# Value products moved next to the second score products in the attention loop of a one-core MoE and attention kernel

### What is the reference?

```python
x = x + 0.5 * ffn(layernorm(x), ...)          # 8 experts, top 2, capacity 640
# attention on layernorm(x), b=2, n=2048, H=16, DH=16
q = concatenate([q[:, :, :prefix, :], rope(q[:, :, prefix:, :], sin, cos)], axis=-2)
k = concatenate([k[:, :, :prefix, :], rope(k[:, :, prefix:, :], sin, cos)], axis=-2)
attn = einsum('bhqd,bhkd->bhqk', q, k) * scale
attn = softmax(attn, axis=-1)
out = einsum('bhqk,bhkd->bhqd', attn, v)
x = x + out.transpose(0, 2, 1, 3).reshape(b, n, c) @ w_proj + b_proj
x = x + 0.5 * ffn(layernorm(x), ...)
```

### Which lines change?

On TensorE, the value products of the step before are issued directly behind the second score products. Maxima 2 and 3 both follow them. Until now maximum 2 stood ahead of the value products. No other engine's program is changed.

```diff
                             if real:
                                 scores(x, u, 1, r)
-                            if exists(h):
-                                maxima(h, t, mr, 2, 3)
                             if real and u:
                                 values(x, u - 1, r)
                             elif real and not (isinstance(x, int) and x == 0):
                                 values(x - 1, KT - 1, (r - 1) % CYCLE)
                             if exists(h):
-                                maxima(h, t, mr, 3, 4)
+                                maxima(h, t, mr, 2, 4)
```

### What does the profiler show before the change?

How to read it: one execution, slowest core, us unless ns; L and a number is a source line. 1 busy time by engine, 2 the same in 40 slices (tenths; PEclk the granted TensorE clock), 3 DMA queues, 4 the chain that set the end, 5 groups by cost and what they waited for, 6 DMA issues and landing times. The chain is left out here.

```text
span 2497.1 us, 39367 instructions
## 1 busy us (share of the span) xinstructions
PE 2136.3 (86%) x12753; PEld 1207.3 (48%) x12753; DVE 1956.5 (78%) x3742; ACT 1257.1 (50%) x1333; POOL 517.0 (21%) x484
## 2 busy tenths in 40 slices
PE   4279996787999999999999999999999995649997
PEld 4279995443333333333333333333333324549997
DVE  5466674887899998998998998998999936746665
ACT  2132322210677776776776776776777781223222
POOL 5734343662000000000000000000000003634443
PEclk9999998985899999999999999998999997769999
DMA  7533445232000000000000000000000013414442
GB/s 256 192 103 93 90 111 150 103 130 90 3 33 7 34 31 24 17 31 27 14 31 32 9 34 32 6 35 31 6 34 33 12 39 116 165 53 115 114 95 40
DMA packets 99283, 160.67 MB, mean 64 GB/s; under 512 B 15524, under 2 KB 70116, under 8 KB 95972
## 3 DMA queue, kind: packets, MB, share of 16 engines
q1 hardware_dynamic: 78980, 124.35, 14.7%
q0 software_dynamic: 17664, 27.41, 5.7%
q10 hardware_dynamic: 2464, 6.60, 0.7%
HBM read 94.15 MB, written 67.85 MB: 65 GB/s over the span
## 5 line engine op out<-in xcount | busy, mean ns | idle before, releaser
L1374 DVE TENSOR_REDUCE mx<-pM 128x1 f32<-128x512 f32 x2032 | 1261.8, 682 | 138.8 <-PE pM L968 123.5
L1361 ACT ACTIVATE pt<-pS 128x1024 f32<-128x1024 f32 x1024 | 995.5, 1021 | 448.7 <-PE pS L1299 448.2
L968 PE MATMUL pM<-hk,hq 48*128 48x512 f32 x2032 | 774.4, 465 | 71.5 <-DVE mx L1374 35.6
L968 PEld LDWEIGHTS pM<-hk,hq 48*128 48x128 f32 x2032 | 352.2, 191 | 758.9 <-DVE mx L1374 723.2
L1299 PE MATMUL pS<-hq,hk 50*128 50x512 f32 x2048 | 627.1, 432 | 15.7 <-issue 13.0
L1312 PE MATMUL pOv<-pt,vh 128*32 128x512 f32 x4096 | 558.8, 618 | 0.7 <-ACT pt L1361 0.7
L1299 PEld LDWEIGHTS pS<-hq,hk 50*128 50x128 f32 x2048 | 316.2, 189 | 43.9 <-ACT pt L1361 24.1
L1429 POOL CAST mp<-mx 128x16 fp32r<-128x16 f32 x32 | 6.3, 197 | 1380.5 <-DVE mx L1382 1380.5
L854 ACT ACTIVATE hfe<-pHe,b1ce 128x640 f32<-128x640 f32 x128 | 101.5, 794 | 346.4 <-PE pHe L805 182.3
L1312 PEld LDWEIGHTS pOv<-pt,vh 128*32 128x32 f32 x4096 | 81.2, 108 | 133.4 <-issue 112.4
L577 POOL DMA_INDIRECT slots<-rowsr,destr x128 | 127.6, 997 | 50.4 <-issue 37.1
(11 more groups left out here) (159 smaller groups left out, 2760.0 us busy)
## 6 DMA issues: line engine op xcount, KB each, us to landing
W<-L_ffn_w SPq DMA_DIRECT2D x32, 1024.0 KB, 8.0
qk_parts<-spl SPq DMA_DIRECT2D x32, 512.0 KB, 2.8
XEe<-slots SPq DMA_DIRECT2D x16, 645.0 KB, 4.3
hq<-qk_parts SPq DMA_DIRECT2D x32, 256.0 KB
hk<-qk_parts SPq DMA_DIRECT2D x32, 256.0 KB
attn<-oe SPq DMA_DIRECT2D x64, 128.0 KB
slots<-empty ACTq DMA_DIRECT2D x8, 645.0 KB, 11.7
XR<-L_attn_x SPq DMA_DIRECT2D x8, 512.0 KB, 5.5
```

Source lines behind the costliest of these rows:

```text
L968: return nc.tensor.matmul(bank, q[r:r + QROWS, t * P:(t + 1) * P], k[r:r + QROWS, j * CHUNK:(j + 1) * CHUNK], start=True, stop=True)
L1361: nc.scalar.activation(pt[u % RING][:, g], pS[:, g], ACT.Exp, scale=DH ** -0.5).then_inc(exped, 1)
L1374: nc.vector.tensor_reduce(out=mx4[q][:, s:s + 1], in_=pM[:, bank[s], :], axis=AX.X, op=ALU.max).then_inc(m_reduced, 1)
```

### What were the times without the change?

| | before |
|---|---|
| median of 3 runs | 2501.86 us |
| profiled execution, its own time | 2499.26 us |
| its span in the trace | 2497.1 us |
| PE busy | 2136.3 us (86%) |
| DVE busy | 1956.5 us (78%) |
| ACT busy | 1257.1 us (50%) |
| POOL busy | 517.0 us (21%) |

### Faster or slower?

Change in run time: +15.2%.

| | before | after |
|---|---|---|
| median | 2497.82 us (4 runs, 2486.95 to 2503.55) | 2901.2 us (4 runs, 2861.29 to 2929.45) |
| ratio to before | | 1.152 (95% interval 1.1437 to 1.1603) |
| profiled execution, its own time | 2499.26 us | 2910.73 us |
| its span | 2497.1 us | 2908.6 us |
| mean granted clock of TensorE | 0.934 | 0.798 |

The kernel is slower by 403 us, or 16%, by these medians. The ratio is lower because it leaves out executions over 1.5% above the fastest of their kernel, here 2910.73 us (the profiled one) and 2929.45 us, and so rests on 2861.29 and 2891.67 us, whose mean clocks of 0.821 and 0.807 are low as well. First the regular step at the full clock, from the timeline of the kernel after (start, length, engine, source line). Line 1372 is now the reduce of a maximum, and line 1359 the exponential; the other numbers are as before.

What follows compares the result with a forecast made beforehand. A loop through TensorE and VectorE was taken to bound each step, growing from 2.70 to 2.94 us: 123 us more over 512 steps, some 10 us back at unit ends, giving 2615 us from about 2498, range 2575 to 2660.

Steps and rivals of the forecast that it cites:

- The mechanism at the full clock: Regular attention step: a longer loop through TensorE and VectorE replaces the 2.70 us one, at 2.92 us, taken as 2.94.
- From maximum 1 to the burst: End of the new loop: two score products, the last starting about 0.22 us behind maximum 1, then 0.42 to the burst.
- the one from the step to the total: Whole attention: 0.24 us more in each of 512 steps, 123 us.
- 10 us back: At a unit's end: VectorE's idle time hides part of the work, such as four transposes of 0.83 us; some 10 us.
- the exponentials stay off the path: At the burst: it needs only exponentials that the second score products already waited for, so no time is added.
- The rival outcome: Maximum 1 finds its bank free, only VectorE's 2.48 us a step bind: about 2390 us; chance 0.03 for over 1% faster.

### Why was the prediction wrong?

**The mechanism at the full clock was right.** The prediction said that the change opens the loop of value burst, maximum 3, its reduce and maximum 2 (2.70 us a step), and closes a longer one of value burst, maximum 2, its reduce, maximum 1 of the next step, the second score products and the burst, of 2.92 us, taken as 2.94. In the trace after it is 2.93 us in the regular steps wherever the clock is full. From maximum 1 to the burst it reckoned 0.64 us, and 0.67 were measured.

**The step that failed** is the one from the step to the total: "0.24 us more in each of 512 steps, 123 us". It priced all steps at the full clock and left out a term, the time that the new order spends at the low one. The main cause of the measured loss is that TensorE's clock stayed at 0.50 for 922 us of the attention instead of 134, at 4.58 us a step. Of the 403 us lost by the medians, about 290 are the clock: with two score products of each step issued a second time, in time that TensorE spent waiting, the kernel took 2609.8 us instead of 2901.2. The other 116 us or so are the order: that kernel against 2494.0 us of before, and 118 us by the steps (0.23 us in each of 512).

**Why the clock stays low.** Five times in the attention, from one pass of its loop to the next, the program stalls, for 2.4 to 3.2 us in TensorE's row where the clock was full before, in the old order and in the new. The clock is at 0.50 behind it. The old order then takes 4.16 us a step and is back at 1.00 some ten microseconds later. The new one takes 4.58 us a step, as its loop of burst (1.86 us at that clock), product, reduce and second scores is longer. It stayed low for 688 us from the start of the attention and for 198 us behind one stall, though it got out within 24 us behind three others. With one score product of each step issued a second time, the step at 0.50 was as long (4.59 us), the clock came back within 22 us of every stall, and the kernel took 2627.9 us. So the runs point to the work that a step holds for its time: too little of it at 0.50 kept the clock low. A dense burst of 52 products behind each stall brought the clock back, and the unchanged new order then held it at 1.00 to the next stall (2663.3 us in all, with 8 such bursts included). The old order, slowed by VectorE to the same 2.92 us a step, kept its 4.16 us at the low clock, and kept its clock: 2621.1 us, mean 0.936.

**Activity and the clock.** In the Trainium skill, page "TensorE: Matmul & The Clock Gate", Part 1, stands that "the default state is throttled, and activity releases the throttle"; the traces agree, with the clock back within 10 us of a stall where two products of each step were issued twice, and not within 85 us where they were not. But a TensorE that the profile counts as 99% busy stayed at 0.50 (from 1426 to 1624 us, for one). The Trainium skill's section on psum-queue depth-cycling, on the same page, tells of short pauses of TensorE between groups of products that make the clock go up and down. The trace does not bear this out here: pauses of 0.31 us in every step did not lower a full clock in some 170 us (1256 to 1425 us), and within the attention the clock fell at the stalls alone.

**The smaller terms.** The prediction gave 10 us back for work at a unit's end that VectorE's new idle time would hide. It did not come. In the timeline of VectorE after, at the full clock, around the end of a unit:

```profile
1311.29 2.56 DVE L1372 TENSOR_REDUCE mx<-pM 128x1 f32<-128x512 f32 x4 [0.46 <-PE pM L968]
1314.82 0.69 DVE L1372 TENSOR_REDUCE mx<-pM 128x1 f32<-128x512 f32 x1 [0.97 <-PE pM L968]
...
1317.75 0.69 DVE L1372 TENSOR_REDUCE mx<-pM 128x1 f32<-128x512 f32 x1 [0.19 <-PE pM L968]
...
1323.79 2.48 DVE L1372 TENSOR_REDUCE mx<-pM 128x1 f32<-128x512 f32 x4 [0.45 <-PE pM L968]
```

Four steps take 12.50 us there, 0.78 more than four times 2.93. In the kernel before, three steps at that place take 8.85 us, 0.75 more than three times 2.70, so nothing was gained:

```profile
1336.71 2.57 DVE L1374 TENSOR_REDUCE mx<-pM 128x1 f32<-128x512 f32 x4 [0.22 <-PE pM L968]
...
1345.56 2.48 DVE L1374 TENSOR_REDUCE mx<-pM 128x1 f32<-128x512 f32 x4 [0.22 <-PE pM L968]
```

In the kernel after, the transposes are partly hidden, but the first of its four steps takes 3.53 us: the last maximum of a unit uses bank 1 and not bank 0, so that maximum 1 of the next step must wait for the reduce of maximum 3, one reduce later than usual. This is read from the code and from the wait of 0.97 us, and was not tested. The forecast that the exponentials stay off the path was right at the full clock. The rival outcome, 2390 us with VectorE never idle, would have needed maximum 1 to find its bank free; TensorE waits there for 0.31 us in every step.

**The range** (2575 to 2660 us) was that of the loop alone. It holds three kernels that have the new order's step or its length together with the clock of before: 2609.8 and 2627.9 us with two or one score product of each step issued again, and 2621.1 us with the old order slowed by VectorE. It misses the one that was asked for. The trace of the kernel before gave a warning: at 635 to 645 us it ran at a clock of 0.50, and its step was 4.16 us there, 1.86 + 0.83 + 0.62 + 0.13 + 0.72 by the terms of its loop. The prediction did not ask how long the new order's step would be at that clock (with two score products in place of the last term, 4.58 us), nor whether it would leave it. That it would stay there so long, no row of the kernel before could show.

**Open.** The run with one product issued again shows that the length of the step at 0.50 alone does not decide. Whether it is the amount of work or how the products lie in the step was not separated further. In the kernel after, one return took 198 us and the next ones 10, 4 and 24 us, which no run explains; nor was the cause of the stall tested. The time at the low clock also goes with the spread of the kernel after: four executions had spans of 2859.2, 2889.6, 2908.6 and 2927.3 us with mean clocks of 0.821, 0.807, 0.798 and 0.793.

### What carries over to other kernels?

A change of order on TensorE has two prices: the loop at the full clock, and the loop at half of it. Where a kernel has stalls that drop the clock, work out the step for both levels, each loop with its products at twice their length and the other engines' parts as they are, and compare the second, in its length and in the work it holds, with a step that is known to get out. A step 9% longer (2.93 against 2.70 us) would have cost some 118 us, 5% of this kernel, and cost 403. Before undoing a reordering, look at the clock in windows of the stage: cheap extra products in time that is spent waiting anyway gave back 291 of 403 us here, though the old order is still 116 us better. Every return behind a stall that was profiled in the old order, also when slowed by VectorE, took at most 24 us.

### What did the hardware show that was not expected?

- The clock can stay at 0.50 through more than 600 us of regular steps (to 1256 us) in which TensorE is counted 99% busy and stops for little more than half a microsecond at most, one stall of 1.55 us aside. The same products in another order, closer together (4.16 us a step and not 4.58), leave it within 6 to 14 us of each stall.
- Holding and regaining the clock are different matters: the order that twice did not regain it for 198 us and more held it at 1.00 for 170 us with a pause of 0.31 us in every step.
- The effect is steep. One extra product to the 12 of a step (8 for scores and maxima, and 4 for values, which the trace counts as 8) took the time from 2901 to 2628 us, and the second one only to 2610 us.
